# Setup of a tiled transformer kernel: order of its loads, place of its weight quantisation and of its zero rows

**Profile.** How to read it: one execution, slowest core, us unless ns; L and a number is a source line. 1 busy time by engine, 2 the same in 40 slices (tenths; PEclk the granted TensorE clock), 3 DMA queues, 4 the chain that set the end, 5 groups by cost and what they waited for, 6 DMA issues and landing times.

```text
span 3272.0 us, 65597 instructions
## 1 busy us (share of the span) xinstructions
PE 2891.8 (88%) x23432; PEld 2321.6 (71%) x23432; DVE 1934.7 (59%) x5751; ACT 1795.7 (55%) x4740; POOL 668.8 (20%) x749
## 2 busy tenths in 40 slices
PE   1789999999999999999999999999999999965573
PEld 1567777877787777777777777777777787743452
DVE  2245666666566565666565666666666666663474
ACT  0356666666566565656666655656566666632131
POOL 0001221111222222222011222222221111122363
PEclk9999999999999999999999999999999999986797
DMA  8101111001111111111001111111110001010377
GB/s 284 44 19 44 51 43 36 27 15 36 36 36 37 36 35 35 35 35 33 9 29 34 34 34 34 34 35 34 35 34 30 16 23 34 19 40 3 72 150 213
DMA packets 163813, 152.53 MB, mean 47 GB/s; under 512 B 46281, under 2 KB 156039, under 8 KB 163152
## 3 DMA queue, kind: packets, MB, share of 16 engines
q1 hardware_dynamic: 140528, 122.95, 12.1%
q0 software_dynamic: 19456, 12.19, 2.6%
q10 hardware_dynamic: 3456, 12.58, 1.0%
HBM read 118.72 MB, written 46.86 MB: 51 GB/s over the span
## 4 chain that ended last, share of the span: by engine, by line
PE 79%; DVE 9%; issue 4%; ACT 3%; SPq 2%; POOL 1%; DMA 1%; POOLq 0%; DVEq 0%; ACTq 0%
PE psS L616 21%; PE psW L616 21%; PE psC L616 10%; PE psB L616 8%; PE psD L616 7%; PE psD L847 4%; PE psW L685 4%; DVE qk L1674 2%; DVE qk L1326 1%; ACT hid L1063 1%; PE psC L737 1%; PE psB L737 1%; SPq L506 1%; DVE prTA L1321 1%; PE psB L633 1%
## 5 line engine op out<-in xcount | busy, mean ns | idle before, releaser
L616 PE MATMUL psW<-prTA,cx 128*128 128x256 f32 x2048 | 514.6, 396 | 45.8 <-issue 26.6
L616 PE MATMUL psS<-cxT,qk 128*128 128x256 f32 x2048 | 495.7, 385 | 16.8 <-DVE qk L1326 14.9
L616 PEld LDWEIGHTS psW<-prTA,cx 128*128 128x128 f32 x2048 | 390.3, 195 | 114.6 <-issue 35.1
L616 PEld LDWEIGHTS psS<-cxT,qk 128*128 128x128 f32 x2048 | 372.1, 192 | 76.1 <-issue 18.9
L986 ACT ACTIVATE prA<-psS,smA 128x256 f32<-128x256 f32 x512 | 237.6, 469 | 211.1 <-DVE smA L1331 207.6
L1331 DVE TENSOR_REDUCE smA<-psS 128x2 f32<-128x512 f32 x256 | 176.7, 690 | 286.7 <-PE psS L616 285.3
L1183 POOL TENSOR_TENSOR stB<-stB,neg_half 128x1 f32<-128x1 f32 x128 | 71.0, 555 | 1334.4 <-DVE stB L1306 1063.4
L1086 ACT ACTIVATE prD<-prD,smD 128x256 f32<-128x256 f32 x512 | 253.2, 499 | 23.1 <-DVE smD L1519 22.8
L957 ACT ACTIVATE qk<-psW 128x512 f32<-128x512 f32 x256 | 152.6, 596 | 158.8 <-PE psW L616 138.7
L1519 DVE CUSTOM_DVE_ANT_0 prD<-psD,mask_add 128x256 f32<-128x256 f32 x512 | 190.6, 419 | 81.5 <-issue 81.4
L993 ACT ACTIVATE prA<-prA,smA 128x256 f32<-128x256 f32 x512 | 231.7, 507 | 0.2 <-DVE smA L1336 0.2
(11 more groups left out here) (266 smaller groups left out, 6113.0 us busy)
## 6 DMA issues: line engine op xcount, KB each, us to landing
cx<-in_ctx SPq DMA_DIRECT2D x32, 512.0 KB, 4.9
cxT<-in_ctxT SPq DMA_DIRECT2D x64, 256.0 KB, 5.3
cxD<-in_ctx SPq DMA_DIRECT2D x32, 512.0 KB
cxTD<-in_ctxT SPq DMA_DIRECT2D x64, 256.0 KB
expert_in<-hid ACTq DMA_DIRECT2D x16, 512.0 KB, 6.3
mask<-in_mask SPq DMA_DIRECT2D x64, 128.0 KB, 2.7
qk<-expert_in SPq DMA_DIRECT2D x32, 256.0 KB, 3.6
cx<-in_L_ffn_W SPq DMA_DIRECT2D x96, 64.0 KB, 2.0
```

The source lines that it names most:

```text
L616: return pe.matmul(out, lhsT, rhs, start=first, stop=last, **kw)
```

**Timings so far.**

- median of three runs: 3276.22 us (3268.94 to 3280.69)
- the profiled execution, its own time: 3273.86 us
- its span in the profile: 3272.0 us
- TensorE busy: 2891.8 us (88%)
- VectorE busy: 1934.7 us (59%)
- ScalarE busy: 1795.7 us (55%)
- GpSimd busy: 668.8 us (20%)
- share of TensorE in the chain that ended last: 79%

**Task.**

```python
x = x + L0_xattn(layernorm(x), ctx, Wq, Wk, Wv, Wo)             # 16 heads of 64 over 256 context rows
x = x + L0_attn(layernorm(x), ...)                              # 16 heads of 16, rotary positions
x = x + L0_ffn(layernorm(x), norm1_w, w1, ..., norm2_w, w2)     # weights quantised to -1, 0, 1
x = x + L1_xattn(ctx, ctx, layernorm(x), mask, Wv, Wk, Wq, Wo, bo)
x = x + L1_attn(layernorm(x), ...)                              # position bias
x = x + L1_ffn(layernorm(x), gate_w, bias, W1, W3, W2, ...)     # 32 experts, 4 per token, capacity 256

def weight_quant(w):
    scale = 1.0 / clip(mean(abs(w)), 1e-5, None)
    return clip(round(w * scale), -1, 1) / scale
```

**Change tried.** Three counts take the place of one: `s_raw` for the raw feed-forward weights, `s_first` for the identity and the weights wq and wkT, `s_once` for the other constants. SyncE issues the first tile's x, then the raw weights, then these three, then the first tile's context, then the rest and the diagonal loads. On VectorE the quantisation stands behind the first tile's first norm; on TensorE the product that sums over partitions goes to `psD` and stands alone ahead of the tiles. The other products and copies of the setup are in functions `late`, called on TensorE, ScalarE and VectorE behind the pass `c == 0`. The 8 MB of zero rows of the experts' table are no longer written by ScalarE from a cleared buffer, but copied by SyncE from a zero constant in DRAM, 16 transfers in each of the passes 1 and 2; the zero rows of the table `out_odd`, before issued four to a pass in passes 1 to 5, are issued nine to a pass in passes 3 and 4. Waits for the new counts stand in the stages of tile 0 that need them first.

```diff
...
-        def const(name, shape, src, dt=F32):
+        first, raw_loads = [], []
+        def const(name, shape, src, dt=F32, loads=once):
             t = sb(name, shape, dt)
-            once.append((t[:], src))
+            loads.append((t[:], src))
             return t
...
-        ident = const("ident", [P, P], a["c_ident"])
+        ident = const("ident", [P, P], a["c_ident"], loads=first)
         head_mask = const("head_mask", [P, 4], a["c_head_mask"])
...
         alibi = const("alibi", [P, H * S], a["c_alibi"])
-        wq = const("wq", [P, DC, H * DH], chunked(a["L0_xattn_Wq"]))
-        wkT = const("wkT", [P, PAIRS, D], chunked(a["L0_xattn_WkT"]))
+        wq = const("wq", [P, DC, H * DH], chunked(a["L0_xattn_Wq"]), loads=first)
+        wkT = const("wkT", [P, PAIRS, D], chunked(a["L0_xattn_WkT"]), loads=first)
         wv = const("wv", [P, DC, H * DH], chunked(a["L0_xattn_Wv"]))
...
         down_raw = raw[:, DC * FF:2 * DC * FF].rearrange("p (c n) -> p c n", n=D)
-        once.append((up_raw, chunked(a["L0_ffn_w1T"])))
-        once.append((down_raw, chunked(a["L0_ffn_w2T"])))
+        raw_loads.append((up_raw, chunked(a["L0_ffn_w1T"])))
+        raw_loads.append((down_raw, chunked(a["L0_ffn_w2T"])))
...
         s_once, s_diag, s_zero = sem("s_once"), sem("s_diag"), sem("s_zero")
+        s_first, s_raw = sem("s_first"), sem("s_raw")
         s_tables = sem("s_tables")
...
-        def run(eng, order, stages, extra=None):
+        def run(eng, order, stages, extra=None, late=None):
...
                 body(Tile(c))
+                if c == 0 and late is not None:
+                    late()
             with eng.Fori(0, (TILES - 8) // 2) as i:
...
         def _(sp):
+            def load_x(t):
+                sp.dma_start(xa[:, t.par, :], a["x"][bass.ts(t.row(), P), :]).then_inc(in_x[t.par], 16)
+            def load_context(t):
+                p = t.par
+                samples = bass.ts(t.row(), 2)
+                sp.dma_start(cx[:, p], a["ctx"][samples].rearrange("b (k p) d -> p (b k) d", p=P)).then_inc(in_cx[p], 16)
+                for b in range(2):
+                    sp.dma_start(cxT[:, p, :, b, :], a["ctxT"][t.row() * 2 + b].rearrange("(c p) k -> p c k", p=P)
+                                 ).then_inc(in_cx[p], 16)
+            load_x(Tile(0))
+            for dst, src in raw_loads:
+                sp.dma_start(dst, src).then_inc(s_raw, 16)
+            for dst, src in first:
+                sp.dma_start(dst, src).then_inc(s_first, 16)
+            load_context(Tile(0))
             for dst, src in once:
...
-                p = t.par
-                samples = bass.ts(t.row(), 2)
                 if t.back(2).exists:
                     sp.wait_ge(tail.sem, tail.at(t.back(2), "x1"))
-                sp.dma_start(xa[:, p, :], a["x"][bass.ts(t.row(), P), :]).then_inc(in_x[p], 16)
-                sp.dma_start(cx[:, p], a["ctx"][samples].rearrange("b (k p) d -> p (b k) d", p=P)).then_inc(in_cx[p], 16)
-                for b in range(2):
-                    sp.dma_start(cxT[:, p, :, b, :], a["ctxT"][t.row() * 2 + b].rearrange("(c p) k -> p c k", p=P)
-                                 ).then_inc(in_cx[p], 16)
+                load_x(t)
+                load_context(t)
...
             def traffic(t):
-                if t.exists and (t.i is not None or t.c < TILES):
+                if t.exists and (t.i is not None or 1 <= t.c < TILES):
                     load(t)
...
                     load_weights(Tile(1))
-                if t.i is None and 1 <= t.c <= 5:
-                    for n in range(4 * (t.c - 1), min(4 * t.c, TILES * P // CAP + 1)):
+                if t.i is None and 1 <= t.c <= 2:
+                    for n in range(E // 2 * (t.c - 1), E // 2 * t.c):
+                        sp.dma_start(expert_in[bass.ts(n, CAP), :], a["c_zero_rows"]).then_inc(s_zero, 16)
+                if t.i is None and 3 <= t.c <= 4:
+                    for n in range(9 * (t.c - 3), min(9 * (t.c - 2), TILES * P // CAP + 1)):
                         sp.dma_start(out_odd[bass.ts(n, CAP), :], a["c_zero_rows"]).then_inc(s_tables, 16)
...
-            pe.wait_ge(s_once, 16 * len(once))
-            pe.wait_ge(s_diag, 16 * len(diag_loads))
-            pe.wait_ge(s_setup_pool, 9)
+            pe.wait_ge(s_setup_pool, 8)
             pe.wait_ge(s_setup_dve, 2)
-            mm(psW[:, 0:2], ones[:], wsum[:], True, True)
-            mm(psW[:, P:2 * P], diag[:, 0, :], diag[:, 1, :], True, True).then_inc(s_setup_pe, 1)
-            for c in range(DC):
-                ins = mm(psS[:, c * D:(c + 1) * D], diag[:, 2, :], woT_x[:, c, :], True, True)
-            ins.then_inc(s_setup_pe, 1)
-            pe.wait_ge(s_setup_dve, 14)
-            pe.wait_ge(s_setup_act, 3)
+            mm(psD[:, 0, 0:2], ones[:], wsum[:], True, True).then_inc(s_setup_pe, 1)
+            def late():
+                pe.wait_ge(s_once, 16 * len(once))
+                pe.wait_ge(s_diag, 16 * len(diag_loads))
+                mm(psD[:, 1, 0:P], diag[:, 0, :], diag[:, 1, :], True, True).then_inc(s_setup_pe, 1)
+                for c in range(DC):
+                    ins = mm(psC[:, 0, c * D:(c + 1) * D], diag[:, 2, :], woT_x[:, c, :], True, True)
+                ins.then_inc(s_setup_pe, 1)
...
             def a_xt(t):
+                if t.i is None and t.c == 0:
+                    pe.wait_ge(s_first, 16 * len(first))
                 pe.wait_ge(front.sem, front.at(t, "xn"))
...
             def a_v(t):
+                if t.i is None and t.c == 0:
+                    pe.wait_ge(s_once, 16 * len(once))
                 pe.wait_ge(mixed.sem, mixed.at(t, UNITS - 1))
...
             def f_xt(t):
+                if t.i is None and t.c == 0:
+                    pe.wait_ge(s_setup_dve, 14)
                 pe.wait_ge(ffn.sem, ffn.at(t, "in_quant"))
...
             def m_gu(t):
+                if t.i is None and t.c == 0:
+                    pe.wait_ge(s_setup_act, 3)
                 pe.wait_ge(route.sem, route.at(t, "xnT"))
...
-            run(pe, TENSOR_ORDER, {k: v for k, v in locals().items() if k in STAGE_NAMES})
+            run(pe, TENSOR_ORDER, {k: v for k, v in locals().items() if k in STAGE_NAMES}, late=late)
...
-            act.wait_ge(s_once, 16 * len(once))
-            copy(gate_w[:], gate_bf).then_inc(s_setup_act, 1)
-            copy(sw13[:], sw13_bf).then_inc(s_setup_act, 1)
-            copy(sw2[:], sw2_bf).then_inc(s_setup_act, 1)
-            act.wait_ge(s_setup_pool, 4)
-            zero_rows = expert_in.rearrange("(n p r) d -> n p (r d)", p=P, r=4)
-            for n in range(E * CAP // (4 * P)):
-                act.dma_start(zero_rows[n], hid[:]).then_inc(s_zero, 16)
+            def late():
+                act.wait_ge(s_once, 16 * len(once))
+                copy(gate_w[:], gate_bf).then_inc(s_setup_act, 1)
+                copy(sw13[:], sw13_bf).then_inc(s_setup_act, 1)
+                copy(sw2[:], sw2_bf).then_inc(s_setup_act, 1)
...
             def a_qp(t, c, g):
+                if t.i is None and t.c == 0 and (c, g) == (0, 0):
+                    act.wait_ge(s_setup_dve, 11)
                 act.wait_ge(front.sem, front.at(t, f"qk_ps{2 * c + g}"))
...
-            run(act, SCALAR_ORDER, {k: v for k, v in locals().items() if k in STAGE_NAMES})
+            run(act, SCALAR_ORDER, {k: v for k, v in locals().items() if k in STAGE_NAMES}, late=late)
...
             pool.memset(neg_half[:], -0.5).then_inc(s_setup_pool, 1)
-            pool.memset(hid[:], 0.0).then_inc(s_setup_pool, 1)
             pool.memset(ones[:], 1.0).then_inc(s_setup_pool, 1)
...
             pool.memset(vC[:, :, 2 * HD:], 1.0).then_inc(s_setup_pool, 1)
+            pool.wait_ge(s_setup_pool, 8)
...
                 if t.i is None and t.c == 0:
-                    pool.wait_ge(s_zero, 16 * (E * CAP // (4 * P)))
+                    pool.wait_ge(s_zero, 16 * E)
                     pool.wait_ge(s_tables, 32)
...
-            dve.wait_ge(s_once, 16 * len(once))
-            dve.tensor_reduce(wsum[:, 0:1], raw[:, 0:DC * FF], AX.X, ALU.add, apply_absolute_value=True).then_inc(s_setup_dve, 1)
-            dve.tensor_reduce(wsum[:, 1:2], raw[:, DC * FF:2 * DC * FF], AX.X, ALU.add, apply_absolute_value=True).then_inc(s_setup_dve, 1)
-            dve.wait_ge(s_setup_pe, 2)
-            dve.tensor_scalar(wmean[:], psW[:, 0:2], 1.0 / (D * FF), EPS, ALU.mult, ALU.max).then_inc(s_setup_dve, 1)
-            dve.wait_ge(s_setup_dve, 3)
-            dve.reciprocal(wscale[:], wmean[:]).then_inc(s_setup_dve, 1)
-            dve.tensor_scalar(wdeq[:], wmean[:], 1.0 / 127.0, None, ALU.mult).then_inc(s_setup_dve, 1)
-            n = 5
-            for k, out in enumerate((up_w, down_w)):
-                w = raw[:, k * DC * FF:(k + 1) * DC * FF]
-                dve.wait_ge(s_setup_dve, n)
-                dve.tensor_scalar(w, w, wscale[:, k:k + 1], -1.0, ALU.mult, ALU.max).then_inc(s_setup_dve, 1)
-                dve.wait_ge(s_setup_dve, n + 1)
```

(44 more changed lines are left out.)

**Predicted.** The prediction took the setup standing ahead of tile 0 as the bound: a start 47.5 us earlier, less 2.5 us for put-off products, gives 45 us saved and 3231 us, range 3220 to 3245.

**After the run.** New time over old: 0.9851, so faster.

The changed kernel took 3227.19 us (median of four runs, 3223.57 to 3228.15) against 3275.73 us for the kernel before (median of four): ratio 0.9851, 95% interval 0.9832 to 0.9871, 48.5 us less. The forecast was 3231 us with a range of 3220 to 3245.

A forecast was written before the change was run, and what follows sets the result against it.

The forecast's parts named there:

- the raw weights land by about 11 us, the quantising passes end near 24.5, TensorE is ready near 26: Start of tile 0, at 270 GB/s: first query-key product moves from 73.5 to about 26 us, 47.5 us earlier.
- The two limits: Before tile 0's first query-key product: VectorE's quantising passes end near 24.5 us, TensorE is ready at 26; said to lie close.
- the put-off products (the diagonal and output products of the setup) cost their full 2.5 us inside tile 0: TensorE's order inside tile 0: the setup products put off to there are charged in full, 2.5 us.
- the copies on ScalarE and VectorE fall into idle time: Put-off setup copies on ScalarE and VectorE: should fall into idle time; no cost charged.
- The second tile's x lands in time, with little to spare: Load of tile two's x, behind about 11.4 MB: should land before 60 us, wanted at about 61.5.
- The zero rows hold up tile inputs: First tiles' load queue: 8 MB of zero-row copies delay inputs, say 60 us, about 3291 us; slower at all given 0.02.
- The later stages only shift, so nearly all of it reaches the end: Stages after the start: they only shift, so nearly all of 47.5 - 2.5 = 45 us should reach the end.

**Why the prediction was right.**

The main cause is that tile 0 no longer waits for the setup: its first query-key product starts at 23.43 us instead of 73.52. Of these 50.1 us, 46.7 are left at the end of the two profiled executions and 48.5 between the medians. It takes two parts of the change together. Before, two waits stood one behind the other: VectorE's quantisation waited until 39.54 for the last constant, and TensorE's sum over partitions, which gives it its scale, waited until 51.8 for the last diagonal load.

- The changed kernel with the raw weights loaded last took 3261.07 us, so 33.9 us of the gain were lost; its reductions began at 42.94 instead of 9.44.
- The changed kernel with the put-off products back at the head of the engines' programs took 3263.84 us, so 36.7 us were lost; TensorE stood 37.79 us for the last diagonal load although every other load came in the new order.
- The kernel before with the new order of loads alone took 3284.56 us, 1.0024 of the time before (1.0009 to 1.0039): VectorE was ready 30 us sooner and waited 53.87 us for the mean.

The two losses come to more than the whole gain, so they are not separate shares of it: either wait alone gives back seven tenths or a little more. No run put the zero rows alone back on ScalarE in the changed kernel, so what that third part is worth there stays open. Point by point:

- The step "the raw weights land by about 11 us, the quantising passes end near 24.5, TensorE is ready near 26" was right in kind and 1.7 to 2.6 us too slow. The rate was taken from the first 20 us of the kernel before, 270 GB/s, where small constants were issued first; with large transfers at the head it was 315 GB/s, VectorE's reductions of the raw weights began at 9.44 and the first query-key product started at 23.43. (By the prediction's own rate, the 2.2 MB up to the raw weights come to 10.3 us and not to 11.) The two limits do lie close together, but the other one came last: the prediction let TensorE be the later one, whose query projections ended near 22.1, while VectorE's last pass ended at 22.78, and its copy of those projections behind it (22.69 to 23.37), which the sum had left out, released the product.
- The step "the put-off products (the diagonal and output products of the setup) cost their full 2.5 us inside tile 0" was too dear: they held the next stage up by 1.1 us. They do lie on the path, but there TensorE was in the middle of work, and the 128x256 product took 379 ns instead of 634.
- The step "the copies on ScalarE and VectorE fall into idle time" was right: ScalarE's three ran from 73.63 to 74.7, and it still idled 0.32 us for TensorE before its next copy at 75.02; VectorE's four ran from 122.24 to 123.4, and it still idled 0.37 us before its next instruction, where the kernel before idled 1.44.
- "The second tile's x lands in time, with little to spare" was right, and the margin was less than nothing: VectorE, ready at 54.2 instead of the 61.5 forecast, waited 0.26 us for it. (The loads ahead of it come to 12.3 MB by their sizes, not 11.4.)
- "The zero rows hold up tile inputs" was named as the strongest way to slower and did not come: the kernel before with only the zero rows moved took 3268.97 us, 8.8 us less than before. About 4 us of this are traced: the diagonal loads no longer ran beside 8 MB of stores and were there at 46.9 instead of 51.8, and the first query-key product came 4.4 us earlier; the rest appears only in the last tiles and stays open. The prediction gave this part no gain, and its sum did not need one: in the changed kernel nothing of the start waits for the diagonal loads.
- "The later stages only shift, so nearly all of it reaches the end" was right but for TensorE's clock, which the sum left out. The lead (the time by which the changed kernel is ahead) went from 50.1 to 53.7 us over tile 0's first attention, where 17 us ran at half clock before (granted 0.50, the level of 1.2 and not of 2.4 GHz) and 3.4 after, and back to 50.3 by the masked attention of tile 0, where the changed kernel met two more such stretches. The last 3 us or so went in the last tile, ahead of the experts, over 198 products that ran at a mean granted clock of 0.71 before and 0.62 after. No run isolated the clock; the single times of the kernel before differ by more than that (3268.94 to 3280.69).

So the mechanism held and two sizes were off, both to the slow side: the start by 2.6 us and the put-off products by 1.4. What the clock took back later hid a part of that, and 45 us forecast stand against 48.5 measured.

The Trainium skill, "DMA: Bandwidth & Descriptors", section "Issuing engines are not separate DMA queues", says that transfers started by different engines end on the same 16 DMA engines and interleave. The trace agrees: the eight last diagonal loads, 1 KB each, took a median of 5.4 us to land beside ScalarE's stores, 1.9 us in the kernel before with only the zero rows moved, and 1.5 us in the changed kernel.

**What to carry to other kernels.**

When a setup stands ahead of the first tile, follow each of its waits separately and ask what stands behind it in the other engines' programs: here the early load was worth nothing (3284.56 us) while a product of 2 columns waited behind 24 tiny loads that it didn't need, and taking that wait away without the early load kept only a third of the gain (3261.07 us against 3227.19), the zero rows moved included. A count that covers all loads makes the first user wait for the last one; give the loads of the first users their own counts, and put what is needed late behind the first tile, where its cost was 1.1 us. Bulk stores that nobody waits for soon belong away from the small loads that somebody does wait for: here that brought the first product 4.4 us forward.

**What was not expected of the hardware.**

The same 128x256 product took 634 ns in the setup before, right after TensorE had stood idle for 51.8 us, and 379 ns in the middle of tile 0 after; the rows of both stretches show a granted clock of 1.00. From before, the four setup products (52.78 to 54.69); the four of after stand above (68.14 to 69.17):

```profile
52.78 1.91 PE L616 MATMUL psS<-area_c 128*128 128x256 f32 x4
```

The Trainium skill, "TensorE: Matmul & The Clock Gate", section "What's actually happening", says that the idle state is the slow one, 1.2 GHz, and that activity releases it to 2.4 GHz. The durations fit that: in the changed kernel, where the granted clock is 0.50 from 113.0 to 115.4 us, a product of that shape takes 634 ns too. The granted clock right after the idle stretch doesn't show it, so for work there the durations say more than that column.

The stores slowed not only the landing of the small diagonal loads but also their issuing: with the new order of loads alone SyncE took 23.3 us to issue all 24 of them (39.80 to 63.09) beside ScalarE's stores, and 11.1 us (38.83 to 49.92) in the changed kernel, without those stores.
